# Adapter and expert kernel on eight cores: x put into the y banks by ScalarE, the first load on two queues, 12 warm-ups, and the gamma copy moved on ScalarE

## The chip, the cores and the metric

The kernel runs on all 8 cores of one Trainium2 chip. Each core computes its own 8 of the 64 batch entries; the cores exchange nothing. The metric is device time in microseconds of the slowest core. Lower is better.

## What is computed

The input x is 64 sequences of 32 tokens with 128 features. Two layers follow, each added to what came in (cut from the reference):

```python
# layer 0: an adapter chosen by the language id of each sequence, then a layer norm
h = relu(einsum('bsh,bha->bsa', x, W1[lang]) + b1[lang])
y = x + einsum('bsa,bah->bsh', h, W2[lang]) + b2[lang]
normed = (y - mean(y)) * rsqrt(var(y) + 1e-5)
x = x + normed * gamma[lang] + beta[lang]
# layer 1: eight experts and a shared one (F = 512), mixed by gates per sequence
out_e = (silu(x @ Wg[e]) * (x @ Wu[e])) @ Wd[e]
x = x + (1 - sg) * sum_e gate[e] * out_e + sg * out_shared
```

## The kernel before

A core holds 256 tokens (N = 256, two blocks of 128) and features D = 128. All 10 languages' adapters are stacked: the 320 hidden columns go through three hidden banks (KA = 3). A product with the tile away, driven by the tile chosen (which row of the language each token has), pushes the columns of the other languages far below zero, so that the relu removes them.

**Loads.** SyncE (SP) issues one load small_in of 659 columns: x transposed (256), W1 (320) and 83 columns of gates, biases, language ids and shared gates. Then w2_in (192 KB, the adapter's second weight, named w_in in the rows), then the experts' weights, 512 KB of gate and up and 256 KB of down for each of nine experts, expert 1 first. ScalarE's queue issues only tables_in (beta and gamma).

**TensorE (PE)** runs a hand-written order. 16 warm-up products on constants (busy(WARM), L436), a wait for small_in, the hidden products (hidden(i), L443) and push_away(i) (L447), then x into the two y banks by a product with the identity (L459), then the adapter's second product onto them (L469, three parts by two token blocks). The products with the tables for gamma (L477) and beta (L482) and with x (L483) follow, then FILL = 8 products on constants, which stand where PE would wait for the layer norm, then the normalised rows (L490), four more fillers, and the experts: gate (L504 for expert 0, L494 to L496 for the others, where each product is three with high and low parts), up (L515) and down (L541).

**Around it.** ScalarE (ACT) warms its table, makes the relu of hidden banks 0 and 2 (L254), copies gamma (L284) and makes the high parts of the weights (L264, weight_high); VectorE (DVE) makes chosen (L324), the relu of hidden bank 1 (L331), the norm's statistics (L340 to L345), centered (L349), one of the two scaled identities (L353) and the low parts (L365). GpSimd makes the inverse root (L242). All waits are semaphores. Buffers: the y banks are up_ps[1] and gate_ps[2] of PSUM.

The order on ScalarE before the experts is `weight_high(1, 0)`, gamma copy, `weight_high(1, 1)`, scaled identity, x2T copy, x2T_hi, `input_high(1)`, then the silus. `weight_high(1, m)` waits for expert 1's gate and up weights (s_gu1).

Of the kernel before, what the change touches and what calls it, by code (L numbers as in the profile page):

```python
# [10 lines left out]
ACT = mybir.ActivationFunctionType  # L11

P = 128
# [3 lines left out]
CORES = 8  # L17

def adapter_moe(nc, small, w2, tables, gate_up, down, outT):  # L20

# [6 lines left out]
    D, N = outT.shape  # L28
    L, _, _ = tables.shape
    EX, _, F = down.shape  # L30
    E = EX - 1
    KA = w2.shape[1]
    A = QUAD
    LA = L * A
    B = (small.shape[1] - N - LA - KA) // (E + 2)
    S = N // B
    TT = N // P
    KF = F // P
# [7 lines left out]

    NP, NH = 3, 4
    LAG = 2
    WARM, FILL, FILL_COPY = 16, 8, 4

    SPLIT = [4, 5, 8, 9, 12, 13, 14, 15, 16]
    SPLIT_DOWN = sorted({g // HALVES for g in SPLIT})
# [3 lines left out]
    with ctx:  # L56
# [6 lines left out]
        def sem(name):  # L63
            return ctx.enter_context(nc.semaphore(name))
# [3 lines left out]
        gu_hi = sb("gu_hi", [P, EX - 1, 2, F], F32R)  # L68
        gu_lo = sb("gu_lo", [P, EX - 1, 2, F], F32R)

        at = [0, N, N + LA, N + LA + B * E, N + LA + B * E + KA, N + LA + B * E + KA + B, small.shape[1]]
        small_in = sb("small_in", [P, small.shape[1]])
        x_in, w1_in, gates_in, b1_in, lang_bits, shared_in = (small_in[:, a:z] for a, z in zip(at, at[1:]))
        w2_in = sb("w2_in", [P, KA, D])
        tables_in = sb("tables_in", [P, 2, D])
        lang_f = sb("lang_f", [P, B])
        row_i = sb("row_i", [P, 1], I32)
# [5 lines left out]
        ident = sb("ident", [P, P])  # L83
# [34 lines left out]
        hid_ps = [gate_ps[0], gate_ps[1], up_ps[0]]  # L118
        y_ps = [up_ps[1], gate_ps[2]]
# [2 lines left out]
        x2T_ps = [down_ps, spare_ps]  # L122
        assert KA == len(hid_ps) and TT == len(y_ps)

        s_small = sem("s_small")
        s_w2 = sem("s_w2")
        s_tables = sem("s_tables")
        s_gu = [sem(f"s_gu{e}") for e in range(EX)]
# [4 lines left out]
        s_ident = sem("s_ident")  # L133
# [68 lines left out]

        @block.sync
        def _(sp):
            sp.dma_start(small_in[:, :], small).then_inc(s_small, 16)
            sp.dma_start(w2_in[:, :, :], w2).then_inc(s_w2, 16)

            def load_gate_up(e):
                sp.dma_start(gu_raw[:, e, :, :], gate_up[e]).then_inc(s_gu[e], 16)

            def load_down(e):
                sp.dma_start(dn_raw[:, e, :], down[e]).then_inc(s_dn[e], 16)

# [29 lines left out]

        @block.scalar
        def _(act):
            act.wait_ge(s_zero_tab, 1)
            act.dma_start(tables_in[0:L, :, :], tables).then_inc(s_tables, 16)
            act.wait_ge(s_neg_half, 1)
            nc.scalar.activation(warm[:, :], neg_half[:, 0:1], ACT.Silu)

            act.wait_ge(s_small, 16)
            for i, n in ((0, P), (2, TAIL)):
# [9 lines left out]
            def weight_high(e, m):  # L262
                act.wait_ge(s_gu[e], 16)
                nc.scalar.activation(gu_hi[:, e - 1, m, :], gu_raw[:, e, m, :], ACT.Copy).then_inc(s_whi, 1)  # L264

            def input_high(e):
                act.wait_ge(s_xs, e + 1)
                nc.scalar.activation(xs_hi[:, e, :], xs[:, e, :], ACT.Copy).then_inc(s_xshi, 1)
# [6 lines left out]
            def h_high(g):  # L275
                n = split_half(g)
                act.wait_ge(s_h, g + 1)
                if n >= NS:
                    act.wait_ge(s_down, SPLIT[n - NS] + 1)
                nc.scalar.activation(h_hi[:, n % NS, :], h[:, g % NH, :], ACT.Copy).then_inc(s_hhi, 1)  # L280

            weight_high(1, 0)
            act.wait_ge(s_gamma_ps, 1)
            nc.scalar.activation(gamma_tok[:, :, :].rearrange("p t d -> p (t d)"), gamma_ps[:, 0:TT * D],  # L284
                                 ACT.Copy).then_inc(s_gamma, 1)
            weight_high(1, 1)
            act.wait_ge(s_ident, 1)
            act.wait_ge(s_rstd, 1)
            nc.scalar.activation(diag[:, 1, :], ident[:, :], ACT.Copy, scale=rstd[:, 1:2]).then_inc(s_diag_act, 1)
# [1 line left out]
            nc.scalar.activation(x2T[:, 0:P], x2T_ps[0][:, 0:P], ACT.Copy).then_inc(s_x2T, 1)  # L291
            act.wait_ge(s_x2T, TT)
            nc.scalar.activation(x2T_hi[:, :], x2T[:, :], ACT.Copy).then_inc(s_x2hi, 1)
            input_high(1)
            silu_of(0)
            silu_of(1)
# [134 lines left out]
        def _(pe):  # L431
            filler = nc.const_aps.tensor(1.0, [P, N], BF16)

            def busy(times):
                for _ in range(times):
                    nc.tensor.matmul(fill_ps[:, 0:N], filler[:, 0:P], filler, start=True, stop=True)  # L436

            busy(WARM)

            pe.wait_ge(s_small, 16)  # L440

            def hidden(i):
                nc.tensor.matmul(hid_ps[i][:, 0:N], small_in[:, N + i * P:N + (i + 1) * P], x_in, start=True, stop=False)  # L443

            def push_away(i):

                nc.tensor.matmul(hid_ps[i][:, 0:N], away[:, i, :], chosen[:, :], start=False, stop=True).then_inc(s_hid_ps, 1)  # L447

            hidden(0)
            hidden(1)  # L450
            pe.wait_ge(s_away, 1)
            pe.wait_ge(s_chosen, 1)
# [1 line left out]
            push_away(1)  # L454
            hidden(2)
            push_away(2)
            pe.wait_ge(s_ident, 1)
            for t in range(TT):
                nc.tensor.matmul(y_ps[t][:, 0:D], x_in[:, t * P:(t + 1) * P], ident[:, :], start=True, stop=False)  # L459
            pe.wait_ge(s_w2, 16)  # L460
            for i in range(KA):
                if i == 1:
# [5 lines left out]
                for t in range(TT):  # L468
                    mm = nc.tensor.matmul(y_ps[t][:, 0:D], hid[:, i, t * P:(t + 1) * P], w2_in[:, i, :],  # L469
                                          start=False, stop=i == KA - 1)  # L470
                    if i == KA - 1:
                        mm.then_inc(s_y, 1)

            pe.wait_ge(s_tables, 16)
            pe.wait_ge(s_onehot, 1)
            for t in range(TT):
                mm = nc.tensor.matmul(gamma_ps[:, t * D:(t + 1) * D], onehot[:, t * P:(t + 1) * P], tables_in[:, 1, :],  # L477
                                      start=True, stop=True)
# [98 lines left out]
    return nc  # L577

INPUTS = ["small", "w2", "tables", "gate_up", "down"]  # L580

# [38 lines left out]
```

## Time and profile before

| what | us |
|---|---|
| median of 3 runs (58.14 to 61.66) | 58.24 |
| the profiled execution, its own time | 58.09 |
| its span on the slowest core (core 4) | 56.6 |
| spans of the other cores | 55.5 to 56.5 |
| PE busy / DVE busy / ACT busy on core 4 | 52.2 / 40.7 / 32.7 |

The time counts 1.5 us more than the span, which runs from the first to the last instruction of the core. The rows below are of the profiled execution. A row of the timeline reads: start, duration in us, engine, line, operation, what is written from what, the tile's size, count, and in brackets how long the engine was idle before and what ended it. A PE row of several products ends with the tail of the last one, which the next row overlaps.

### The profile page before, as it was taken

What the parts mean: (1) busy time and instruction counts of PE and PEld (TensorE: products, weight loads), DVE (VectorE), ACT (ScalarE), POOL (GpSimd) and SP (SyncE); (2) the same over time, 40 slices, a digit from 0 to 9 for tenths busy, and PEclk for the clock granted to TensorE, in tenths of its full rate; (3) what the DMA queues carried; (4) which work ended last, traced back from release to release, by engine and by line L of the source; (5) the groups of instructions that cost most, each with busy time, mean ns of one, the idle gap of its engine ahead of it and who ended that gap; (6) DMA issues with size and microseconds to landing.
All of it is one profiled execution on the core that took longest, in us unless ns stands there. A gap on an engine that the chain in (4) does not pass through costs nothing.

```text
span 56.6 us, 1261 instructions; the slowest of 8 cores (55.5 to 56.6 us)
## 1 busy us (share of the span) xinstructions
PE 52.2 (92%) x367; PEld 47.7 (84%) x367; DVE 40.7 (72%) x87; ACT 32.7 (58%) x64; POOL 2.7 (5%) x12
## 2 busy tenths in 40 slices
PE   2998999999999999999999999999999999999900
PEld 2664799967899999999999999999999999997700
DVE  0204464679548998899899699899699999299130
ACT  0073081645874695675986855987939957734000
POOL 3720000400000000000000000000000000000000
PEclk9999999999999999999999999999999999999999
DMA  0499799998798999999400000000000000000002
GB/s 0 47 294 293 180 327 307 287 356 264 240 214 323 409 361 327 290 367 316 184 29 12 0 0 0 0 0 0 0 0 0 0 0 12 0 6 0 0 0 93
DMA packets 3050, 7.83 MB, mean 138 GB/s; under 512 B 346, under 2 KB 612, under 8 KB 3044
## 3 DMA queue, kind: packets, MB, share of 16 engines
q1 hardware_dynamic: 3024, 7.74, 45.7%
q8 instruction: 3, 0.05, 0.3%
q14 instruction: 3, 0.02, 0.1%
q10 hardware_dynamic: 20, 0.01, 0.1%
HBM read 7.62 MB, written 0.13 MB: 137 GB/s over the span
## 4 chain that ended last, share of the span: by engine, by line
PE 86%; DMA 7%; issue 1%; DVE 1%; DVEq 0%
PE down_ps L541 14%; PE gate_ps L494 7%; PE gate_ps L495 7%; PE gate_ps L496 7%; DMA small_in<-in_small 7%; PE up_ps L494 6%; PE up_ps L496 6%; PE up_ps L495 6%; PE down_ps L494 4%; PE down_ps L496 4%; PE down_ps L495 4%; PE gate_ps L504 3%; PE gate_ps L443 3%; PE up_ps L515 3%; PE gate_ps L436 2%; PE gate_ps L469 1%
## 5 line engine op out<-in xcount | busy, mean ns | idle before, releaser
L260 ACT ACTIVATE silu<-gate_ps 128x512 f32<-128x512 f32 x18 | 10.8, 598 | 9.0 <-PE gate_ps L496 8.6
L369 DVE TENSOR_TENSOR h<-up_ps,silu 128x512 f32<-128x512 f32 (+1 forms) x18 | 12.1, 673 | 4.5 <-ACT silu L260 2.9
L365 DVE TENSOR_TENSOR gu_lo<-gu_raw,gu_hi 128x512 fp32r<-128x512 f32 x16 | 10.9, 686 | 0.0
L494 PE MATMUL gate_ps<-x2T_hi,gu_hi 128*128 128x256 f32 x32 | 10.7, 334 | 0.0
L264 ACT ACTIVATE gu_hi<-gu_raw 128x512 fp32r<-128x512 f32 x16 | 9.8, 622 | 0.0
L541 PE MATMUL down_ps<-h,dn_raw 128*128 128x256 f32 x36 | 9.2, 379 | 0.0
L495 PE MATMUL gate_ps<-x2T_hi,gu_lo 128*128 128x256 f32 x32 | 9.0, 280 | 0.0
L496 PE MATMUL gate_ps<-x2T_lo,gu_hi 128*128 128x256 f32 x32 | 8.9, 279 | 0.0
L496 PE MATMUL up_ps<-xs_lo,gu_hi 128*128 128x256 f32 x31 | 8.7, 281 | 0.0
L494 PE MATMUL up_ps<-xs_hi,gu_hi 128*128 128x256 f32 x31 | 8.7, 281 | 0.0
L495 PE MATMUL up_ps<-xs_hi,gu_lo 128*128 128x256 f32 x31 | 8.7, 279 | 0.0
L541 PEld LDWEIGHTS down_ps<-h,dn_raw 128*128 128x128 f32 x36 | 6.2, 190 | 0.5
L495 PEld LDWEIGHTS gate_ps<-x2T_hi,gu_lo 128*128 128x128 f32 x32 | 6.1, 190 | 0.2
L494 PEld LDWEIGHTS gate_ps<-x2T_hi,gu_hi 128*128 128x128 f32 x32 | 6.1, 189 | 0.2
L436 PE MATMUL gate_ps<-const-bfloat16-1.0 128*128 128x256 bf16 x28 | 5.2, 354 | 1.1 <-PEq L573 1.1
L388 DVE TENSOR_TENSOR h_lo<-h,h_hi 128x512 fp32r<-128x512 f32 x9 | 6.1, 683 | 0.0
L280 ACT ACTIVATE h_hi<-h 128x512 fp32r<-128x512 f32 x9 | 5.6, 623 | 0.9 <-DVE h L369 0.9
L496 PEld LDWEIGHTS gate_ps<-x2T_lo,gu_hi 128*128 128x128 f32 x32 | 6.1, 189 | 0.0
L496 PEld LDWEIGHTS up_ps<-xs_lo,gu_hi 128*128 128x128 f32 x31 | 5.8, 188 | 0.0
L494 PEld LDWEIGHTS up_ps<-xs_hi,gu_hi 128*128 128x128 f32 x31 | 5.8, 188 | 0.0
L495 PEld LDWEIGHTS up_ps<-xs_hi,gu_lo 128*128 128x128 f32 x31 | 5.8, 188 | 0.0
L494 PE MATMUL down_ps<-h_hi,dn_hi 128*128 128x256 f32 x18 | 5.2, 290 | 0.0
(92 smaller groups left out, 77.5 us busy)
## 6 DMA issues: line engine op xcount, KB each, us to landing
gu_raw<-in_gate_up SPq DMA_DIRECT2D x9, 512.0 KB, 12.7
dn_raw<-in_down SPq DMA_DIRECT2D x9, 256.0 KB, 14.6
small_in<-in_small SPq DMA_DIRECT2D x1, 329.5 KB, 3.7
w_in<-in_w SPq DMA_DIRECT2D x1, 192.0 KB, 4.0
outT<-result SPq DMA_DIRECT2D x1, 128.0 KB, 1.8
tables_in<-in_tables ACTq DMA_DIRECT2D x1, 10.0 KB
```

What stands on the lines that cost most here:

```text
L260: nc.scalar.activation(silu[:, g % NP, :], gate_ps[g % NP][:, :], ACT.Silu).then_inc(s_silu, 1)
L264: nc.scalar.activation(gu_hi[:, e - 1, m, :], gu_raw[:, e, m, :], ACT.Copy).then_inc(s_whi, 1)
L280: nc.scalar.activation(h_hi[:, n % NS, :], h[:, g % NH, :], ACT.Copy).then_inc(s_hhi, 1)
L365: nc.vector.tensor_tensor(gu_lo[:, e - 1, m, :], gu_raw[:, e, m, :], gu_hi[:, e - 1, m, :].bitcast(F32), ALU.subtract).then_inc(s_wlo, 1)
L369: nc.vector.tensor_tensor(h[:, g % NH, cols], up_bank(g, k)[:, cols], silu[:, g % NP, cols], ALU.mult).then_inc(s_h, 1)
L388: nc.vector.tensor_tensor(h_lo[:, n % NS, :], h[:, g % NH, :], h_hi[:, n % NS, :].bitcast(F32), ALU.subtract).then_inc(s_hlo, 1)
L436: nc.tensor.matmul(fill_ps[:, 0:N], filler[:, 0:P], filler, start=True, stop=True)
L443: nc.tensor.matmul(hid_ps[i][:, 0:N], small_in[:, N + i * P:N + (i + 1) * P], x_in, start=True, stop=False)
L494: nc.tensor.matmul(ps, a_hi, b_hi, start=first, stop=False)
L495: nc.tensor.matmul(ps, a_lo, b_hi, start=False, stop=False)
L496: return nc.tensor.matmul(ps, a_hi, b_lo, start=False, stop=last)
L541: mm = nc.tensor.matmul(down_ps[:, 0:N], dn_raw[:, e, d], h[:, g % NH, k * N:(k + 1) * N], start=g == 0 and k == 0, stop=g == G - 1 and k ...
```

## The change

- The single first load becomes three. SP loads first_in (x transposed and the first 128 columns of W1, 384 columns, 192 KB) and then xtok_in (x with tokens on the partitions, 128 KB, a copy of x that was not loaded before); ScalarE's queue loads small_in (the remaining 275 columns, 137.5 KB) ahead of the tables. w2_in and the experts' weights follow xtok_in on SP.
- PE makes 12 warm-ups instead of 16 and then one 128-column product on constants into each y bank, which opens the accumulation. ScalarE overwrites the two banks with x from xtok_in, two copies of 128 by 128. The two identity products of L459 go; before the second adapter product PE waits for s_base.
- hidden(0) waits for first_in alone, hidden(1) for small_in.
- On ScalarE the gamma copy stands ahead of `weight_high(1, 0)`, and `weight_high(1, 1)` stands behind x2T_hi.

```diff
-            sp.dma_start(small_in[:, :], small).then_inc(s_small, 16)
+            sp.dma_start(first_in[:, :], first).then_inc(s_first, 16)
+            sp.dma_start(xtok_in[:, :, :], xtok).then_inc(s_xtok, 16)
             sp.dma_start(w2_in[:, :, :], w2).then_inc(s_w2, 16)
...
+            act.dma_start(small_in[:, :], small).then_inc(s_small, 16)
             act.wait_ge(s_zero_tab, 1)
...
+            act.wait_ge(s_xtok, 16)
+            for t in range(TT):
+                act.wait_ge(s_warm, t + 1)
+                nc.scalar.activation(y_ps[t][:, 0:D], xtok_in[:, t, :], ACT.Copy).then_inc(s_base, 1)
...
-            weight_high(1, 0)
             act.wait_ge(s_gamma_ps, 1)
...
-            weight_high(1, 1)
+            weight_high(1, 0)
...
+            weight_high(1, 1)
             input_high(1)
...
-    WARM, FILL, FILL_COPY = 16, 8, 4
+    WARM, FILL, FILL_COPY = 12, 8, 4
...
+            for t in range(TT):
+                nc.tensor.matmul(y_ps[t][:, 0:D], filler[:, 0:P], filler[:, 0:D], start=True, stop=False).then_inc(s_warm, 1)
+
+            pe.wait_ge(s_first, 16)
...
+            hidden(0)
             pe.wait_ge(s_small, 16)
-            pe.wait_ge(s_ident, 1)
-            for t in range(TT):
-                nc.tensor.matmul(y_ps[t][:, 0:D], x_in[:, t * P:(t + 1) * P], ident[:, :], start=True, stop=False)
+            pe.wait_ge(s_base, TT)
```

TensorE before, from the warm-ups to the second adapter product:

```order
L436 MATMUL gate_ps<-const-bfloat16-1.0 128x256 x16
L443 MATMUL gate_ps<-small_in 128x256 [waits s_small]
L443 MATMUL gate_ps<-small_in 128x256
L447 MATMUL gate_ps<-chosen,away 128x256 [waits s_away,s_chosen]
L447 MATMUL gate_ps<-chosen,away 128x256
L443 MATMUL up_ps<-small_in 128x256
L447 MATMUL up_ps<-chosen,away 128x256
L459 MATMUL up_ps<-ident,small_in 128x128 [waits s_ident]
L459 MATMUL gate_ps<-ident,small_in 128x128
L469 MATMUL up_ps<-w_in,hid 128x128 [waits s_w2,s_hid]
```

And TensorE in the same place now:

```order
L452 MATMUL gate_ps<-const-bfloat16-1.0 128x256 x12
L456 MATMUL up_ps<-const-bfloat16-1.0 128x128
L456 MATMUL gate_ps<-const-bfloat16-1.0 128x128
L462 MATMUL gate_ps<-first_in 128x256 [waits s_first]
L462 MATMUL gate_ps<-first_in,small_in 128x256 [waits s_small]
L466 MATMUL gate_ps<-chosen,away 128x256 [waits s_away,s_chosen]
L466 MATMUL gate_ps<-chosen,away 128x256
L462 MATMUL up_ps<-first_in,small_in 128x256
L466 MATMUL up_ps<-chosen,away 128x256
L487 MATMUL up_ps<-w_in,hid 128x128 [waits s_base,s_w2,s_hid]
```

Four warm-ups and the two identity products are gone, two short openers and the wait for s_base are new, and the load waited for first is the smaller one.

ScalarE before, from its first load to the high part of x2T:

```order
L247 DMA tables_in<-in_tables 10x256 [waits s_zero_tab]
L249 ACTIVATE warm<-neg_half 128x1 [waits s_neg_half]
L254 ACTIVATE hid<-gate_ps,small_in 128x256 [waits s_small,s_hid_ps]
L254 ACTIVATE hid<-up_ps,small_in 64x256 [waits s_hid_ps]
L264 ACTIVATE gu_hi<-gu_raw 128x512 [waits s_gu1]
L284 ACTIVATE gamma_tok<-up_ps 128x256 [waits s_gamma_ps]
L264 ACTIVATE gu_hi<-gu_raw 128x512 [waits s_gu1]
L289 ACTIVATE diag<-ident,rstd 128x128 [waits s_ident,s_rstd]
L291 ACTIVATE x2T<-down_ps 128x128 [waits s_x2T_ps]
L293 ACTIVATE x2T_hi<-x2T 128x256 [waits s_x2T]
```

And ScalarE in the same place now:

```order
L256 DMA small_in<-in_small 128x275
L258 DMA tables_in<-in_tables 10x256 [waits s_zero_tab]
L260 ACTIVATE warm<-neg_half 128x1 [waits s_neg_half]
L265 ACTIVATE up_ps<-xtok_in 128x128 [waits s_xtok,s_warm]
L265 ACTIVATE gate_ps<-xtok_in 128x128 [waits s_warm]
L270 ACTIVATE hid<-gate_ps,small_in 128x256 [waits s_small,s_hid_ps]
L270 ACTIVATE hid<-up_ps,small_in 64x256 [waits s_hid_ps]
L299 ACTIVATE gamma_tok<-up_ps 128x256 [waits s_gamma_ps]
L280 ACTIVATE gu_hi<-gu_raw 128x512 [waits s_gu1]
L304 ACTIVATE diag<-ident,rstd 128x128 [waits s_ident,s_rstd]
L306 ACTIVATE x2T<-down_ps 128x128 [waits s_x2T_ps]
L308 ACTIVATE x2T_hi<-x2T 128x256 [waits s_x2T]
```

The two copies into the y banks stand ahead of the first relu, and the gamma copy is no longer behind a wait for expert 1's weights.

## Rows read from the trace of the kernel before

**Rows 1.** The page: busy time of PE, and the chain's shares by engine.

```profile
PE 52.2 (92%) x367; PEld 47.7 (84%) x367; DVE 40.7 (72%) x87; ACT 32.7 (58%) x64; POOL 2.7 (5%) x12
...
PE 86%; DMA 7%; issue 1%; DVE 1%; DVEq 0%
```

**Rows 2.** Spans of three of the eight cores, and mean granted clock.

```profile
core 0: 55.5 us, clock 1.000
...
core 4: 56.6 us, clock 1.000
...
core 6: 56.5 us, clock 1.000
```

**Rows 3.** Chain of waits on core 4, its beginning: start, duration, what.

```profile
1.06 3.70 DMA small_in<-in_small
4.76 0.14 issue
```

**Rows 4.** Timeline of PE on core 4.

```profile
1.10 3.57 PE L436 MATMUL gate_ps<-const-bfloat16-1.0 128*128 128x256 bf16 x16 [1.10 <-PEq L573]
4.89 1.89 PE L443 MATMUL gate_ps<-small_in 128*128 128x256 f32 x4 [0.23 <-DMA small_in<-in_small]
6.62 0.38 PE L447 MATMUL gate_ps<-chosen,away 128*128 128x256 bf16 x2
...
7.27 0.27 PE L447 MATMUL up_ps<-chosen,away 128*128 128x256 bf16 x1
7.38 0.39 PE L459 MATMUL up_ps<-ident,small_in 128*128 128x128 f32 x2
...
7.83 0.39 PE L469 MATMUL up_ps<-w_in,hid 128*128 128x128 f32 x2
...
9.17 0.61 PE L477 MATMUL up_ps<-tables_in,onehot 128*128 128x128 f32 x4
...
10.51 1.05 PE L436 MATMUL gate_ps<-const-bfloat16-1.0 128*128 128x256 bf16 x8
11.69 0.46 PE L490 MATMUL down_ps<-diag,centered 128*128 128x128 f32 x2
```

**Rows 5.** Hidden products of cores 0, 4, 6: ns min/median/max, first and last start.

```profile
L443 PE MATMUL gate_ps<-small_in x4: 379/380/673, 4.5 to 5.5; 128*128 128x256 f32 x4
...
L443 PE MATMUL gate_ps<-small_in x4: 477/634/767, 4.9 to 6.3; 128*128 128x256 f32 x4
...
L443 PE MATMUL up_ps<-small_in x2: 380/422/464, 6.8 to 7.1; 128*128 128x256 f32 x2
```

**Rows 6.** Timeline of ACT on core 4.

```profile
4.51 0.20 ACT L249 ACTIVATE warm<-neg_half 128x1 f32<-128x1 f32 x1
6.99 0.47 ACT L254 ACTIVATE hid<-gate_ps,small_in 128x256 f32<-128x256 f32 x1 [2.28 <-PE gate_ps L447]
...
9.87 0.38 ACT L284 ACTIVATE gamma_tok<-up_ps 128x256 f32<-128x256 f32 x1 [1.15 <-PE up_ps L477]
...
12.25 0.28 ACT L291 ACTIVATE x2T<-down_ps 128x128 f32<-128x128 f32 x1 [0.60 <-PE down_ps L490]
```

**Rows 7.** Timeline of DVE on core 4.

```profile
5.13 0.35 DVE L324 TENSOR_SCALAR chosen<-lang_f,row_f 128x256 bf16<-128x256 f32 x1
...
7.11 0.48 DVE L331 TENSOR_SCALAR hid<-gate_ps,small_in 128x256 f32<-128x256 f32 x1 [0.86 <-PE gate_ps L447]
...
11.26 0.28 DVE L353 TENSOR_SCALAR diag<-ident,rstd 128x128 f32<-128x128 f32 x1 [0.28 <-POOL rstd L242]
```

**Rows 8.** Loads on core 4: when issued, and KB and us from issue to landing.

```profile
1.45 0.61 ACTq L247 DMA_DIRECT2D tables_in<-in_tables  x1
1.49 0.42 SPq L206 DMA_DIRECT2D w_in<-in_w  x1
...
small_in<-in_small SPq DMA_DIRECT2D x1, 329.5 KB, 3.7
w_in<-in_w SPq DMA_DIRECT2D x1, 192.0 KB, 4.0
```

**Rows 9.** Waits on core 1: engine, line, waited for: us in total, times, longest.

```profile
ACT gu_hi L264 <- DMA gu_raw<-in_gate_up: 2.0, 1, 2.0
...
DVE centered L349 <- ACT gamma_tok L284: 0.9, 1, 0.9
...
PE down_ps L490 <- DVE diag L353: 0.5, 1, 0.5
```

More of the change, by code:

```diff
@@ L17, with adapter_moe @@
 CORES = 8
-def adapter_moe(nc, small, w2, tables, gate_up, down, outT):
+def adapter_moe(nc, first, small, xtok, w2, tables, gate_up, down, outT):
     D, N = outT.shape
@@ L34, in adapter_moe @@
     LA = L * A
-    B = (small.shape[1] - N - LA - KA) // (E + 2)
+    B = (small.shape[1] - (LA - P) - KA) // (E + 2)
     S = N // B
@@ L69, in adapter_moe @@
         gu_lo = sb("gu_lo", [P, EX - 1, 2, F], F32R)
-        at = [0, N, N + LA, N + LA + B * E, N + LA + B * E + KA, N + LA + B * E + KA + B, small.shape[1]]
+        at = [LA - P, LA - P + B * E, LA - P + B * E + KA, LA - P + B * E + KA + B, small.shape[1]]
         small_in = sb("small_in", [P, small.shape[1]])
-        x_in, w1_in, gates_in, b1_in, lang_bits, shared_in = (small_in[:, a:z] for a, z in zip(at, at[1:]))
+        gates_in, b1_in, lang_bits, shared_in = (small_in[:, a:z] for a, z in zip(at, at[1:]))
+        first_in = sb("first_in", [P, N + P])
+        x_in = first_in[:, 0:N]
+        xtok_in = sb("xtok_in", [P, TT, D])
         w2_in = sb("w2_in", [P, KA, D])
@@ L123, in adapter_moe @@
         assert KA == len(hid_ps) and TT == len(y_ps)
+        s_first = sem("s_first")
         s_small = sem("s_small")
+        s_xtok = sem("s_xtok")
+        s_warm = sem("s_warm")
+        s_base = sem("s_base")
         s_w2 = sem("s_w2")
@@ L438, in _ @@
             busy(WARM)
-            pe.wait_ge(s_small, 16)
+            for t in range(TT):
+                nc.tensor.matmul(y_ps[t][:, 0:D], filler[:, 0:P], filler[:, 0:D], start=True, stop=False).then_inc(s_warm, 1)
+            pe.wait_ge(s_first, 16)
             def hidden(i):
-                nc.tensor.matmul(hid_ps[i][:, 0:N], small_in[:, N + i * P:N + (i + 1) * P], x_in, start=True, stop=False)
+                w1 = first_in[:, N:N + P] if i == 0 else small_in[:, (i - 1) * P:i * P]
+                nc.tensor.matmul(hid_ps[i][:, 0:N], w1, x_in, start=True, stop=False)
             def push_away(i):
@@ L449, in _ @@
             hidden(0)
+            pe.wait_ge(s_small, 16)
             hidden(1)
@@ L472, in _ @@
                         mm.then_inc(s_y, 1)
+            pe.wait_ge(s_ident, 1)
             pe.wait_ge(s_tables, 16)
@@ L577, in build_program @@
     return nc
-INPUTS = ["small", "w2", "tables", "gate_up", "down"]
+INPUTS = ["first", "small", "xtok", "w2", "tables", "gate_up", "down"]
 def kernel(**inputs):
@@ L612 @@
         rows = [np.broadcast_to(v, (P, v.shape[-1])) for v in everywhere]
-        arrays = {"small": np.concatenate([a["x"][own].reshape(per * S, D).T, w1, *rows], axis=1), **common}
+        arrays = {"first": np.concatenate([a["x"][own].reshape(per * S, D).T, w1[:, 0:P]], axis=1),
+                  "small": np.concatenate([w1[:, P:], *rows], axis=1), **common}
+        arrays["xtok"] = a["x"][own].reshape(per * S // P, P, D).transpose(1, 0, 2)
         in_maps.append({f"in_{name}": np.ascontiguousarray(arrays[name]) for name in INPUTS})
```

## The prediction

> **What bounds the kernel now.** I read the spans of the cores first, then the page's busy times and chain, then the start of the chain and the timelines of core 4, the slowest. PE is busy 92% and carries 86% of the chain [rows 1]. Behind the first load PE has no long wait on core 4, so what this change can move lies between the start and the adapter's second product; from there on the stream of the experts is as long as before, and it starts earlier or later by what happens here. The chain starts with the load of small_in, issued at 1.06 and landed at 4.76, and 0.14 of issue [rows 3]. The first hidden product starts at 4.89; the warm-ups had ended before it [rows 4].
>
 So the slowest core is one whose clock rises late, and I work there.
>
> **The first load and the warm-ups.** PE waited for 329.5 KB and now waits for 192 KB. How much earlier does that land? small_in landed at 4.76, and w_in, 192 KB behind it in the same queue, at 1.49 + 4.0 = 5.5 [rows 3, 8]: 192 KB cost 0.74, so the 137.5 KB taken off cost 0.53 if nothing took their place. But small_in now runs beside it from ScalarE's queue. The ends are 0 (the two loads share everything and land together) and 0.53 (the new load has the engines to itself). I take 0.33: SP issues at once, while a load's issue from ScalarE took 0.61 against 0.42 from SP [rows 8], so first_in should be mostly ahead. It lands near 4.43 and PE starts near 4.56.
>
> The Trainium skill (DMA: Bandwidth & Descriptors, Issuing engines are not separate DMA queues) says that loads begun on several engines run on the same 16 DMA engines and interleave, and that only issue time is saved. By that rule alone the landing gain is at the end of 0, and it is the second rival below. No run shown yet has two large loads beside each other.
>
> Four warm-ups less take 4 x 0.21 off and two 128-column openers put 2 x 0.11 back: PE's constants end at about 4.47 - 0.86 + 0.22 = 3.83, ahead of 4.43. So the fewer warm-ups cost and gain nothing directly on core 4; they only keep the queue clear for the earlier landing.
>
> From 4.56 the four hidden instructions run at the low clock: 0.13 extra for the first, as now, plus 4 x 0.43 = 1.84, and push_away(0) starts at 6.40, against 6.62 [rows 4]. Of the 0.33 only 0.22 is left, since the last instruction had been partly fast. Does small_in hold it up? With the same bytes ahead of it as before it should land near 4.8; hidden(1) wants it at 5.4, and chosen, ready 0.72 after the landing now (5.13 + 0.35 - 4.76) [rows 3, 7], would be there at 5.5, wanted at 6.4. It has 0.6 us in hand.
>
> **The identity products.** They took 7.38 to 7.83, 0.45 us of PE [rows 4]. They covered the relu, and what is late next is hid: ScalarE starts its relu 0.37 after push_away(0) (6.62 to 6.99) and takes 0.47 [rows 4, 6]. An engine's result reaches PE 0.15 later: DVE ends diag at 11.54, PE starts at 11.69 [rows 4, 7]. I use 0.45 instead of 0.37, as push_away(0) is now at the low clock. The adapter's second product starts at 6.40 + 0.45 + 0.47 + 0.15 = 7.47, against 7.83 [rows 4]: **0.36 us earlier**. The last push_away ends near 7.2, so PE then idles about 0.25 where it had none. DVE's relu (7.11 to 7.59) moves along by some 0.2 and is wanted a part later, near 7.9. With no landing gain push_away(0) stays at 6.62 and the start is 7.61, gain 0.22; with 0.53 it is at 6.20, 7.32, gain 0.51. These are the ends of the sum.
>
> **What replaces them.** xtok_in lands behind first_in: 128 KB at 0.74 per 192 KB is 0.5, so near 4.9 to 5.3. ScalarE is free at 4.71 [rows 6]. Two copies of 128 by 128, nearest row x2T at 0.28 each, with twice that as the other end, end between 5.5 and 6.4. The first relu wants ScalarE at 6.85, the s_base wait ends long before 7.47. I cost it at nothing; if xtok_in came 1 us late the relu and all behind it would slip by half of that. w_in slips 0.5 to 6.0, wanted at 7.47: nothing.
>
> **ScalarE's order.** On core 4 gamma's copy starts at 9.87, right behind its product, so the move gives nothing there [rows 6]. On core 1 expert 1's weights came late: ScalarE sat 2.0 in front of weight_high, DVE waited 0.9 for gamma and PE 0.5 at L490 [rows 9]. That core gains 0.5, but core 1 is not the slowest. The new 128 KB delay all weights by up to 0.5, so without the move more cores would meet this wait; with it the delay has no one to hurt. weight_high(1, 1) behind x2T_hi delays the first silu by some 0.2; DVE's first product waits for the up products of expert 0, which end later than that, so I cost it at nothing.
>
> **The sum.** Between the second adapter product and L490 the same chain of statistics stands, 2.5 us from 9.17 to 11.69 [rows 4], and moves as one. So core 4 gains 0.36: 56.6 becomes 56.2. By the same steps core 6 gains a bit more, since all its instructions there were slow. The profiled execution's time was 58.09; 58.09 - 0.36 = **57.7 us**. The median of the runs shown is 58.24, 0.15 above the profiled one, so the change from the median reads as 0.5, about 1%. A measurement of this kernel can tell some 2% from no change.
>
> **Rivals.**
> 1. *The clock rises later, slower than before.* The engine's idle time ahead of the first hidden product grows. Now the constants end at 4.47 and PE starts at 4.89, 0.42; then it is 3.83 to 4.56, 0.73, and a second pause of 0.25 stands in front of the adapter's second product. For it: the rise comes when PE has worked for a while, and it came between 5.0 and 7.0 on different cores [rows 5]. Against it: core 4 had 0.42 of idle and rose at 6.5, in the middle. If on some core the rise slips past the adapter's second product, its 12 instructions (7.83 to 9.17, 1.34) take 1.34 more [rows 4], less the gain of 0.36: +1.0, 59.1. If a rise of 7.0 slips by the 2.0 by which the cores differ, half of that is lost, +0.6, 58.7. It decides only if one late core is hit, since the slowest core counts. The Trainium skill (TensorE: Matmul & The Clock Gate, What's actually happening) ties the clock to how busy PE was recently, and that speaks for this rival. Chance 0.15.
> 2. *No gain from the landing.* The two loads share the DMA engines evenly, first_in lands at 4.76. Gain 0.22, 57.9. For it: 16 engines, one memory. Against it: the engines take work in the order in which it comes, as w_in landed behind small_in [rows 8]. Chance 0.22.
> 3. *The change does not pay at all.* xtok_in's 128 KB, not loaded before, delays the weights so that the wait for expert 0's weights, hidden now, ends last at the first gate product. No wait there is seen on core 4 now. 58.1. Chance 0.06.
> 4. *More than the sum.* The first load's time shrinks in proportion to its bytes, since its packets start slowly: 3.70 x 137.5 / 329.5 = 1.5 at the utmost, cut by the constants' end at 3.83. PE starts near 3.9, push_away(0) near 5.8; the last push_away then ends near 7.0 and the gain is 0.8: 57.3. Chance 0.09.
>
> The forecast, 57.6 to 57.8, has 0.48.
>
> **Range and chances.** Low end 57.2, just under rival 4. The high end holds rivals 2 and 3 and the cheaper half of rival 1: 58.8. Outside remain some 0.04 below and 0.09 above. Faster by over 2% would be below 57.1: 0.07, the far side of rival 4. Slower by over 2% is above 59.4: 0.05, the clock late on a core that is late anyway. Within 2%: 0.88.
>
> **What would show it.** On the slowest core of the changed kernel: first_in landing near 4.4 and small_in near 4.8; four slow hidden instructions; the second adapter product starting near 7.5 with an idle of about 0.25 ahead of it, ended by ScalarE's relu and not by the copies into the y banks; L490's counterpart starting near 11.3; no wait of DVE for gamma on any core. Wrong would be: slow instructions (0.43 apart) beyond 7.2 on any core, which is rival 1; first_in landing with small_in at 4.76, rival 2; the first expert product waiting for gu_raw, rival 3; or a slowest core that is slow for a reason outside the first 12 us.

## The result, and the profile after

| | before | after |
|---|---|---|
| median of 5 runs each | 58.24 us | 58.93 us |
| lowest to highest | 58.14 to 61.66 | 58.68 to 63.74 |
| the profiled execution | 58.09 | 58.89 |
| its slowest core | core 4, 56.6 | core 7, 57.4 |

The ratio is 1.010, with a 95% interval of 1.0071 to 1.013. The changed kernel is 1% slower, where 57.7 was forecast. The median lies 0.13 above the top of the range. From one profiled execution to the other the time went up by 0.80 (58.09 to 58.89), where 0.36 less was worked out. In some executions here, and in most of those of the experiments below, for the kernel before too, some cores show a granted clock near 0.87 and the whole time is near 63.

The page of the changed kernel, busy times and the chain's shares:

```profile
PE 52.6 (92%) x361; PEld 48.1 (84%) x361; DVE 40.8 (71%) x87; ACT 33.1 (58%) x66; POOL 2.7 (5%) x12
...
PE 87%; DMA 6%; issue 1%; DVE 1%; DVEq 0%
```

This is core 7, the slowest now. Beside core 4 before [rows 1], PE has 6 instructions fewer and is busy 0.4 longer. The same products took more time somewhere. The spans of the cores, of which the slow end counts:

```profile
core 3: 56.6 us, clock 1.000
core 4: 57.0 us, clock 1.000
...
core 6: 55.2 us, clock 1.000
core 7: 57.4 us, clock 0.999
```

The fastest core went from 55.5 to 55.2 and the slowest from 56.6 to 57.4 [rows 2]. So the change gives something on some cores and takes something on others. Core 7 comes first. Timeline of PE on core 7 after (columns as in rows 4):

```profile
3.72 0.31 PE L456 MATMUL gate_ps<-const-bfloat16-1.0 128*128 128x128 bf16 x1
4.74 1.19 PE L462 MATMUL gate_ps<-first_in 128*128 128x256 f32 x2 [0.71 <-DMA first_in<-in_first]
5.72 1.06 PE L462 MATMUL gate_ps<-first_in,small_in 128*128 128x256 f32 x2
6.57 0.63 PE L466 MATMUL gate_ps<-chosen,away 128*128 128x256 bf16 x2
7.00 1.06 PE L462 MATMUL up_ps<-first_in,small_in 128*128 128x256 f32 x2
7.85 0.42 PE L466 MATMUL up_ps<-chosen,away 128*128 128x256 bf16 x1
8.06 0.64 PE L487 MATMUL up_ps<-w_in,hid 128*128 128x128 f32 x2
...
9.60 0.39 PE L487 MATMUL up_ps<-w_in,hid 128*128 128x128 f32 x2
...
10.05 0.61 PE L496 MATMUL up_ps<-tables_in,onehot 128*128 128x128 f32 x4
...
12.57 0.46 PE L509 MATMUL down_ps<-diag,centered 128*128 128x128 f32 x2
```

The last push_away takes 0.42 here and 0.27 in [rows 4]: that row alone tells the clock, 0.42 at the low level (1.2 GHz) and 0.27 at the high one (2.4 GHz). All hidden products and the first adapter products are slow; the rise comes near 9.4, against 6.5 on core 4 before. PE idled 0.71 ahead of the first hidden product, against 0.23. What was foreseen is there too: first_in landed at 4.60 and the products followed at once. But the adapter product starts at 8.06 and the tables' at 10.05, where [rows 4] has 7.83 and 9.17. The latter is 0.88 later, and 57.4 is 0.8 more than 56.6. Core 7 did not wait for w_in at all.

Core 4 tells another story. Timeline of PE on core 4 after:

```profile
3.87 0.83 PE L462 MATMUL gate_ps<-first_in 128*128 128x256 f32 x2
...
4.97 0.38 PE L466 MATMUL gate_ps<-chosen,away 128*128 128x256 bf16 x2
...
5.62 0.27 PE L466 MATMUL up_ps<-chosen,away 128*128 128x256 bf16 x1
8.32 0.46 PE L487 MATMUL up_ps<-w_in,hid 128*128 128x128 f32 x2 [2.42 <-DMA w_in<-in_w]
```

Here first_in came early, PE had no idle time before it, and the clock rose early. push_away(0) stands at 4.97 against 6.62 [rows 4], so 1.65 us were won; then PE stood 2.42 in front of the adapter's second weight. The loads of core 4 after (KB, and us from issue to landing), and when SP issued w_in and the first expert's weights:

```profile
gu_raw<-in_gate_up SPq DMA_DIRECT2D x2, 512.0 KB, 8.3
...
first_in<-in_first SPq DMA_DIRECT2D x1, 192.0 KB, 2.7
w_in<-in_w SPq DMA_DIRECT2D x1, 192.0 KB, 6.1
small_in<-in_small ACTq DMA_DIRECT2D x1, 137.5 KB, 2.9
xtok_in<-in_xtok SPq DMA_DIRECT2D x1, 128.0 KB, 3.3
```

```profile
1.95 0.42 SPq L216 DMA_DIRECT2D w_in<-in_w  x1
2.42 0.91 SPq L219 DMA_DIRECT2D gu_raw<-in_gate_up  x2
```

The expert's weights on core 4 before:

```profile
1.96 0.90 SPq L209 DMA_DIRECT2D gu_raw<-in_gate_up  x2
```

So a load of 512 KB is issued 0.47 behind w_in in both kernels (w_in was issued at 1.49 before [rows 8]). What differs is what lies ahead of w_in.

w_in lands at 1.95 + 6.1 = 8.05, where it was 1.49 + 4.0 = 5.49 [rows 8]: 2.56 later. By core its time from issue to landing is 5.3, 5.4, 4.4, 5.7, 6.1, 4.2, 4.3 and 4.1, against 3.5, 3.3, 3.8, 3.6, 4.0, 3.3, 3.4 and 3.7 before. PE waits for it 2.4 on core 4, 1.8 on core 3 and 0.2 to 0.3 on cores 0, 1 and 6. No core shows DVE waiting for gamma.

So there are two theories. **Clock**: the four warm-ups that were taken off leave PE idle ahead of the first hidden product, and on cores where the load comes late the clock rises 2 to 3 us later. **Bytes**: the 128 KB of xtok_in push w_in into a crowd of loads, and its tail comes when PE wants it. The rival to both: **order**, w_in merely stands behind xtok_in in SP's queue and could stand ahead of it.

### The profile page after: what moved, and what is told of

It is laid out like the page before. It is cut to its first block, busy times and chain, and to the rows that moved or that the text cites. A ratio compares the mean times of both kernels' runs of the same rounds, so it can differ in the third digit from the quotient of the medians.

```text
span 57.4 us, 1258 instructions; the slowest of 8 cores (55.2 to 57.4 us)
## 1 busy us (share of the span) xinstructions
PE 52.6 (92%) x361; PEld 48.1 (84%) x361; DVE 40.8 (71%) x87; ACT 33.1 (58%) x66; POOL 2.7 (5%) x12
## 4 chain that ended last, share of the span: by engine, by line
PE 87%; DMA 6%; issue 1%; DVE 1%; DVEq 0%
PE down_ps L560 14%; PE gate_ps L513 7%; PE gate_ps L514 7%; PE gate_ps L515 6%; PE up_ps L513 6%; PE up_ps L515 6%; PE up_ps L514 6%; DMA first_in<-in_first 6%; PE down_ps L513 4%; PE down_ps L515 4%; PE down_ps L514 4%; PE gate_ps L462 4%; PE gate_ps L523 3%; PE up_ps L534 3%; PE gate_ps L452 2%; PE up_ps L487 2%
## 5 line engine op out<-in xcount | busy, mean ns | idle before, releaser
L452 PE MATMUL gate_ps<-const-bfloat16-1.0 128*128 128x256 bf16 x24 | 4.4, 343 | 1.1 <-PEq L592 1.1
## 6 DMA issues: line engine op xcount, KB each, us to landing
small_in<-in_small ACTq DMA_DIRECT2D x1, 137.5 KB, 3.8
```

## The experiments

I compare the spans of single cores whose granted clock was above 0.96, over all executions, with those of the kernel before on the same chip. The number in brackets behind a median is how many cores it is taken over. What a trace shows (late cores, waits, landings) is from one profiled execution each. A core is called late where its last push_away is at the low clock (0.42, once 0.33, instead of 0.27). A line with "after" edits the changed kernel, one with "before" the kernel before.

**Four warm-ups back** (after):

```diff
-    WARM, FILL, FILL_COPY = 12, 8, 4
+    WARM, FILL, FILL_COPY = 16, 8, 4
```

> The changed kernel with 16 warm-ups instead of 12, nothing else. The constants then end at about 4.47 + 0.22 = 4.69 instead of 3.83, so PE is never idle for 0.9 us ahead of the first hidden product. Theory C (PE's idle time lets its clock rise late on some core): no core rises after about 7.2 us and the granted clock of every core reads 1.000; but the wait for w_in of up to 2.4 us stays, so about 58.6 us, ratio to the kernel before 1.000 to 1.008. Theory L (only the late w_in counts): as the changed kernel, ratio 1.01, late clock or not. If neither: a core still rises at 9 us with no idle ahead of it.

Measured: ratio of whole executions to before 1.0008 (0.9936 to 1.008), all of them with cores near 0.86. Single cores: median 56.25 (24 of them) beside 56.00 before. No core was late. PE still waited for w_in, 1.3 on core 1, 1.7 on core 5 and 0.3 on core 6. The clock part is gone, the bytes part stays.

**w2 ahead of xtok on SP** (after), alone and with 16 warm-ups:

```diff
-            sp.dma_start(xtok_in[:, :, :], xtok).then_inc(s_xtok, 16)
             sp.dma_start(w2_in[:, :, :], w2).then_inc(s_w2, 16)
+            sp.dma_start(xtok_in[:, :, :], xtok).then_inc(s_xtok, 16)
```

> The changed kernel with SP's loads in the order first_in, w_in, xtok_in. Theory L: w_in lands at 5 to 5.5 us on all cores, nobody waits for it; what sets the time is then the core whose clock rises late, 57.2 to 57.4 us of span as core 7 in the changed kernel, so 58.6 to 58.9 us, ratio 1.005 to 1.01. If late w_in alone made it slower: 57.8 us, ratio 0.992. xtok_in lands 1 us or so later; if it is as late as w_in was (up to 8.2 us) the wait for s_base replaces the wait for w_in and nothing is gained.

> Both edits: 16 warm-ups and w_in ahead of xtok_in. If theories C and L together are the whole loss, both waits go and the gain of the removed identity products shows: 57.9 to 58.1 us, ratio 0.993 to 0.998. The first hidden product starts near 4.7, no earlier than before, so only about 0.2 us is left of the 0.36 forecast. If xtok_in takes w_in's place as the late load: ratio 1.00 to 1.01.

Measured: 56.85 (34 cores) and 56.55 (14), both beside 56.00. Two cores of the first were late, none of the second. Waits on core 5 of the kernel with the order alone (us in total, times, longest):

```profile
ACT up_ps L265 <- DMA xtok_in<-in_xtok: 3.2, 1, 3.2
...
PE up_ps L487 <- ACT hid L270: 2.1, 1, 2.1
```

Now xtok_in is the late one. ACT stands in front of the copies, the relu stands behind them, and PE waits for the relu. Whichever load comes last has the tail, so order falls. The forecast had named this chain ("if xtok_in came 1 us late the relu and all behind it would slip"), for the wrong load.

**12 warm-ups in the kernel before:**

```diff
-    WARM, FILL, FILL_COPY = 16, 8, 4
+    WARM, FILL, FILL_COPY = 12, 8, 4
```

> The kernel before with 12 warm-ups instead of 16, nothing else. PE then idles from 3.62 to about 4.9 us, 1.2 us, where it was at most 0.42. Theory C: on some cores the clock rises after 8 us, the slowest span goes to 57.5 to 58, the time to 59 to 59.7 us, ratio 1.013 to 1.025, and some cores read a granted clock below 1. If idle time ahead of the first product doesn't matter: ratio 0.999 to 1.001, since the load is what the first product waits for.

Measured: single cores 57.40 (26) beside 56.00. The ratio of whole executions is 1.0216 (1.0084 to 1.0348), but every one of them had cores near 0.86, so the single cores are the evidence. Three of eight cores were late. Timeline of PE on core 2:

```profile
4.84 2.04 PE L443 MATMUL gate_ps<-small_in 128*128 128x256 f32 x4 [1.02 <-DMA small_in<-in_small]
...
7.96 0.42 PE L447 MATMUL up_ps<-chosen,away 128*128 128x256 bf16 x1
...
8.80 0.39 PE L469 MATMUL up_ps<-w_in,hid 128*128 128x128 f32 x2
```

The number of warm-ups alone does it, with nothing else of the change: an idle time of 1.02 instead of 0.23 [rows 4], and the second adapter product at 8.80 instead of 7.83.

**The 128 KB alone** (before, with a load that nothing reads):

```diff
+            sp.dma_start(xtok_in[:, :, :], xtok).then_inc(s_xtok, 16)
             sp.dma_start(w2_in[:, :, :], w2).then_inc(s_w2, 16)
```

> The kernel before with one load more, 128 KB of xtok between small_in and w_in on SP, that nothing reads. Theory L (a load of the adapter that comes third in line lands late, since it is still on its way when the experts' loads start): w_in lands at 6.5 to 8.3 us instead of 5.5, PE waits for it 1 to 2 us on two or three cores ahead of the second adapter product, ratio 1.003 to 1.01. Rival (128 KB cost only their 0.5 us of stream): w_in lands at about 6.0 and no PE wait for it, ratio 1.000.

Measured: 63.39 (63.24 to 63.56) beside 62.86; single cores 56.30 (10) beside 56.00. PE waited for w_in 0.8 on core 4 and 0.7 on core 6. All eight cores now show the wait of [rows 9]. Waits on core 1:

```profile
ACT gu_hi L267 <- DMA gu_raw<-in_gate_up: 2.4, 1, 2.4
...
DVE centered L352 <- ACT gamma_tok L287: 1.3, 1, 1.3
...
PE down_ps L493 <- DVE diag L356: 1.0, 1, 1.0
```

The bytes cost in two places: at w_in, and at gamma behind expert 1's weights. The gamma move, which the change also makes, covers the second.

**The experts' loads held until w_in has landed** (after):

```diff
+            sp.wait_ge(s_w2, 16)
             load_gate_up(1)
```

> The changed kernel in which SP waits for w_in to land before it issues the first expert load. Theory L by contention with the core's own expert loads: w_in lands at 5.5 to 6 us on every core and PE's wait for it is gone; but the weights come later, expert 0's at 12 us or later, so PE may wait at the first expert product and the time is 59 to 60 us. Rival (the lateness comes from the other cores or from the load itself): w_in still lands at 7 to 8 us on some cores.

Measured: w_in landed 4.0 to 4.8 after its issue on all cores, mean 4.39, against 4.1 to 6.1, mean 4.94. So the tail beyond 4.8 comes from expert loads in flight beside it. It is not the whole: the mean was 3.58 in the kernel before, and on core 1, where the first products were early, PE still waited for w_in. Its landing and PE's wait on core 1:

```profile
w_in<-in_w SPq DMA_DIRECT2D x1, 192.0 KB, 4.8
```

```profile
PE up_ps L488 <- DMA w_in<-in_w: 1.2, 1, 1.2
```

The kernel itself is worse (57.35 beside 56.00): on seven of the eight cores PE waited 0.2 to 1.2 for expert 0's weights, and ACT waited up to 2.4 for weights to split.

**The gamma order alone, and the split with it** (before, 16 warm-ups, identity products kept):

```diff
-            weight_high(1, 0)
             act.wait_ge(s_gamma_ps, 1)
...
-            weight_high(1, 1)
+            weight_high(1, 0)
...
+            weight_high(1, 1)
             input_high(1)
```

> The kernel before with ScalarE's new order alone (gamma copy ahead of expert 1's weight split). On the cores on which expert 1's weights land after 9 us DVE waited up to 0.9 us for gamma and PE 0.5; these waits go. Theory (a small true gain, hidden in the changed kernel by the rest): the late cores gain up to 0.5 us, ratio 0.996 to 1.000. Rival (the move is without effect, since the slowest core is never one of these): 1.000, and if the later weight_high(1, 1) matters: above 1.002.

> The kernel before with the first load split over both queues and ScalarE's new order; identity products and 16 warm-ups stay, no xtok load. w_in is again second on SP. Theory: first_in lands at 3.7 to 4.4 us, w_in at about 5.5, no wait for w_in; PE starts at 4.47 on most cores, right behind its constants, no late clock; gain 0.1 to 0.3 us on the slow cores, ratio 0.993 to 0.998. Rival (the split gives nothing, the late clock sets the slowest core whatever the start): 0.999 to 1.001.

Measured: 55.90 and 55.75 beside 56.00 (36 and 44 cores). Neither had a late core. The second adds to the edit above:

```diff
-            sp.dma_start(small_in[:, :], small).then_inc(s_small, 16)
+            sp.dma_start(first_in[:, :], first).then_inc(s_first, 16)
...
+            act.dma_start(small_in[:, :], small).then_inc(s_small, 16)
```

**The changed kernel on another chip**, no edit:

> The changed kernel once more, beside the versions below on one chip, for a second sample of eight cores. Theories C and L: PE waits for w_in on three or more cores, up to 2 us; at least one core whose first hidden product starts after 4.6 us keeps the low clock past 8 us; slowest undisturbed core 57 to 57.5 us of span, ratio 1.005 to 1.013. If neither shows on these eight cores and the ratio is 1.01 all the same, the cause is elsewhere.

Measured: 63.55 beside 62.79, single cores 56.75 (36) beside 56.05. One core late, and PE waited for w_in 1.0 to 1.8 on three others. Both mechanisms came again.

**xtok on ScalarE's queue** (after, 16 warm-ups):

```diff
-            sp.dma_start(xtok_in[:, :, :], xtok).then_inc(s_xtok, 16)
...
             act.dma_start(small_in[:, :], small).then_inc(s_small, 16)
+            act.dma_start(xtok_in[:, :, :], xtok).then_inc(s_xtok, 16)
```

> The changed kernel with 16 warm-ups and the xtok load moved to ScalarE's queue, between small_in and the tables, so that w_in is second on SP again. Theory L by the place in line: w_in lands at 5 to 5.5 us, no PE wait for it; xtok_in, second on its own queue, lands before 6 us, so the wait for s_base is hidden as well: ratio 0.993 to 0.998, the best of the versions with the ScalarE copies. Rival (the bytes count, not the place: 650 KB ahead of the experts' weights instead of 522 KB): one of w_in and xtok_in lands after 7 us on some cores and PE waits, ratio 1.00 to 1.01.

Measured: single cores 56.90 (48) beside 56.05, 0.85 slower. w_in took 3.6 to 6.6 from issue and xtok_in 3.8 to 6.8, and on cores 0, 2, 5 and 6 both took over 5. So it is the bytes, and not the queue that carries them. Its whole time, though, was 60.78 beside 62.79; the last section comes back to that.

**The split without the gamma order** (before):

> The kernel before with the first load split over both queues, nothing else (16 warm-ups, identity products, old order on ScalarE). Theory: part of the gain of the split with the gamma order, first hidden product at 4.5 to 4.7 us on all cores instead of up to 4.9; undisturbed cores 0.1 to 0.2 us below those of the kernel before, ratio 0.996 to 1.000, with DVE still waiting for gamma on cores with late weights. Rival: all of that version's gain came from the gamma order, then 1.000 here.

> The split first load with ScalarE's new order a second time, as a check of the best version: undisturbed cores 0.2 to 0.3 us below those of the kernel before, ratio 0.993 to 0.998; nobody waits for w_in or gamma. Rival: the first result was chance, 1.000.

The edit of the first is the last diff above without the gamma order; the second repeats the pair. Measured: 56.40 (18) and 55.70 (40) beside 56.05. Waits on core 4 of the split alone:

```profile
ACT gu_hi L268 <- DMA gu_raw<-in_gate_up: 2.7, 1, 2.7
...
DVE centered L353 <- ACT gamma_tok L288: 1.5, 1, 1.5
...
PE down_ps L496 <- DVE diag L357: 1.2, 1, 1.2
```

An earlier start of the adapter with weights that land no earlier turns into the gamma wait. Without the move the split pays nothing here; that rests on 18 cores.

**The change without xtok's load** (after), with 12 and with 16 warm-ups. The y banks are filled from first_in, which holds x with the features on the partitions, so y is not the reference's here; the copies, their shapes and all that follows are the same.

```diff
-            sp.dma_start(xtok_in[:, :, :], xtok).then_inc(s_xtok, 16)
...
-            act.wait_ge(s_xtok, 16)
+            act.wait_ge(s_first, 16)
...
-                nc.scalar.activation(y_ps[t][:, 0:D], xtok_in[:, t, :], ACT.Copy).then_inc(s_base, 1)
+                nc.scalar.activation(y_ps[t][:, 0:D], first_in[:, t * P:(t + 1) * P], ACT.Copy).then_inc(s_base, 1)
```

> The changed kernel without the xtok load: ScalarE copies columns of first_in (x with the features on the partitions, so the values of y are not the reference's) into the y banks, with the same shapes and waits. 12 warm-ups. Only the late clock is left of the two causes. Theory: nobody waits for w_in; if the late clock is the larger part of the loss, some cores keep the low clock past 8 us and the slowest undisturbed core is 57 to 57.5; ratio 1.00 to 1.005. If the load was the larger part: ratio 0.99 to 0.995.

> The same without the xtok load (y filled from first_in, not the reference's values), and with 16 warm-ups: both causes taken away. This is the change as the forecast saw it, split load, no identity products, copies by ScalarE, gamma first. Theory: undisturbed cores 0.3 to 0.6 us below those of the kernel before, ratio 0.990 to 0.996, and better than the split with the gamma order alone (-0.3 us) by about 0.2 us, which is what the identity products are worth behind the relu. Rival: the relu hides them altogether, no better than that version.

Measured with 12: median 55.90 (40) beside 55.95, but one core in ten above 57.7 (56.6 before). Cores 4 and 6 were late. In the one execution in which every core was above 0.96 the whole time was 59.42, beside 57.98 in the one such of the kernel before. PE on core 4:

```profile
4.65 1.19 PE L459 MATMUL gate_ps<-first_in 128*128 128x256 f32 x2 [0.61 <-DMA first_in<-in_first]
...
7.77 0.42 PE L463 MATMUL up_ps<-chosen,away 128*128 128x256 bf16 x1
7.98 0.63 PE L484 MATMUL up_ps<-w_in,hid 128*128 128x128 f32 x2
```

Measured with 16: median 55.60 (30 cores) beside 55.95, none above 56.5, no wait for any load. PE on core 0:

```profile
4.68 1.17 PE L459 MATMUL gate_ps<-first_in 128*128 128x256 f32 x2
...
6.44 0.38 PE L463 MATMUL gate_ps<-chosen,away 128*128 128x256 bf16 x2
...
7.10 0.27 PE L463 MATMUL up_ps<-chosen,away 128*128 128x256 bf16 x1
7.43 0.46 PE L484 MATMUL up_ps<-w_in,hid 128*128 128x128 f32 x2
```

On this core the two rows stand where the forecast had them, at 6.40 and 7.47, and the median gain is 0.35 where 0.36 was worked out. That both agree so closely is partly luck: the first product starts here behind 16 warm-ups at 4.68 and not at 4.56, and on the other cores the adapter product starts anywhere from 6.49 to 7.62. In whole time the versions with 12 and 16 stand at 62.37 and 62.59 beside 63.03; there the cores near 0.86 are the slowest, so these times do not show the late ones.

**Split and gamma order with 12 warm-ups** (before):

> The best version so far (split load, gamma order, identity products) with 12 warm-ups instead of 16. PE's constants end at 3.6 us and it idles up to 1 us. Theory C: late clocks on cores where first_in lands after 4.3; undisturbed cores' worst spans 57.5 to 58, 0.5 to 1 us above the version with 16; ratio 1.005 to 1.015. Rival: the earlier landing makes the idle short enough: 0.995.

Measured: median 56.15 (34), one core in ten above 57.9, beside 55.95 and 56.6. Cores 1 and 4 were late, with 1.15 and 0.70 idle ahead of their first product; the one execution with every core above 0.96 took 59.37, beside 57.98. Taking warm-ups off costs without the copies too.

**Once more the pair without xtok, and the change:**

> The split first load with ScalarE's new order, 16 warm-ups and the identity products, a third time, for a comparison with the kernel before in whole executions. Theory: 0.2 to 0.3 us faster, ratio 0.994 to 0.997; no last push_away at the low clock on any core, no wait for w_in or gamma. Rival: no difference that can be measured, 0.998 to 1.002.

> The changed kernel a third time, on the same chip as the version before it in this call: ratio 1.007 to 1.013 if the first comparison holds, a wait for w_in of over 1 us on at least one core, and with a chance of two in three a core that keeps the low clock past 8 us.

Measured: the pair 55.90 (40 cores) beside 56.00, with a tail (one in ten above 58.1) that its profile, where no core was late, doesn't explain; in whole time 62.90 beside 63.02. The changed kernel 56.85 (30), 63.91 in whole time, two cores late and six waiting for w_in, up to 2.5. Over three runs the pair stands 0.30, 0.35 and 0.10 below the kernel before on single cores. That it beats it in whole executions is not shown.

## Why the prediction was wrong

Two terms that the prediction put at nothing were not nothing. One is the four warm-ups ("the fewer warm-ups cost and gain nothing directly on core 4"): on core 7, the slowest of the profiled execution, the clock rose late. The other is the place of w_in behind xtok_in ("w_in slips 0.5 to 6.0, wanted at 7.47: nothing"): on core 4, the second slowest, PE waited 2.42 for it. The two causes side by side, as medians of single cores less those of the kernel before on the same chip, and in brackets the same for the span that one core in ten exceeds:

| | 12 warm-ups | 16 warm-ups |
|---|---|---|
| with xtok's load | +0.70 and +0.85 (+1.3, +1.7) | +0.25 (-0.05) |
| without it | -0.05 (+1.1) | -0.35 (-0.3) |

The entries come from three chips, and the bracketed span is rough: the kernel before alone gives 56.5 to 57.15 for it from one set of runs to the next. The row without the load is the firmest, since both of its runs stand beside the same runs of the kernel before. xtok's load costs 0.6 with 16 warm-ups (+0.25 less -0.35), and with 12 it costs 0.75 to 0.9. Taking four warm-ups off costs mostly in the tail: it adds 1.4 without the load and 1.35 to 1.75 with it to what one core in ten exceeds. With the load a part of the tail is another thing: 2 of 36 and 5 of 30 cores had a mean granted clock of 0.971 and spans of 58.3 to 59.2, which the last section shows; without the load no core of either version did. As the slowest of eight cores counts, the tail decides.

- **The landing.** 4.43 was worked out for first_in. By core it landed 2.7 to 3.5 after its issue at 1.05, mean 3.04, so at 4.09; small_in before landed 2.6 to 3.7 after 1.06, mean 3.30, so at 4.36. The gain is 0.27 on average where 0.33 was taken, near enough; the spread over the cores, 0.8, is three times as wide, and the forecast had none. ScalarE issued small_in at 1.06 in 0.40, as quickly as SP, and not in the 0.61 assumed; it landed 0.2 to 0.3 behind first_in and held nobody up. So the two loads together were complete 3.26 after their issue on average, and the single load of the same 329.5 KB had taken 3.30: the split saved next to nothing in all, and what it gave PE is that first_in is complete ahead of the rest. The Trainium skill (DMA: Bandwidth & Descriptors, Issuing engines are not separate DMA queues) says that loads begun on several engines interleave and that only issue time is saved, and these means agree. That the part waited for lands no earlier, which the prediction took from that rule as its end of 0, does not follow from it.
- **"The fewer warm-ups cost and gain nothing directly on core 4"** is the step that failed on the slowest core, and it was wrong on both sides. They gain where the load is early: on cores 1, 3 and 5 before, the first product stood at 4.46 or 4.47 behind the warm-ups, and cores 3 and 4 after start at 3.92 and 3.87. They cost where it is late, by the clock. On core 7 the adapter product starts at 8.06 and not at 7.47, 0.59 late: 0.17 of that was there at push_away(0) (6.57 instead of 6.40), the rest is hidden(2) and the last push_away at the low clock. Then the adapter's products take 1.99 (8.06 to 10.05) and not 1.34, 0.65 more. The forecast's 56.2 and these 1.24 are the 57.4 measured.
- **The identity products and the copies.** From push_away(0) to the adapter product 1.21 before [rows 4]; 1.07 was worked out and 0.99 and 1.00 measured on the two cores after that waited for nothing and had the high clock (6.09 to 7.08 on core 2, 5.87 to 6.87 on core 5). The copies are hidden whenever xtok_in is in time; ACT waited for it up to 1.2 and PE not at all. Right.
- **"w_in slips 0.5 to 6.0, wanted at 7.47: nothing"** is the step that failed on cores 3 and 4. Its landing slipped by 1.8 on average (1.49 + 3.58 to 1.95 + 4.94), up to 2.56. The 0.5 was the price of 128 KB from the spacing of small_in and w_in, the two loads at the head of the queue before; 0.46 of the slip lies already in its issue (1.95 less 1.49). With the experts' loads held it landed at 1.96 + 4.39 = 6.35 on average, 1.3 later than before, so most of the slip is the bytes ahead of it; the loads behind it add 0.55 on average (4.94 less 4.39) and the tail beyond 4.8. Before, a 512 KB load came as close behind w_in, and it took 4.0 at most. That splits the slip by one profile on another chip, so the shares are rough. And w_in is wanted earlier than 7.47 on the very cores where first_in is early: 4.97 + 1.0 = 6.0 on core 4, so there its slack was nearly zero. I had worked it out on one core with one landing.
- **Rival 1** came in, on the slowest core. Its price of 58.7 to 59.1 holds the 58.93 measured, in part by luck: it counted up to 1.34 in the adapter's products, where 0.65 was lost, and nothing ahead of them, where 0.59 was. Its chance of 0.15 was too low. The argument against it was one core of the kernel before, with 0.42 from the end of the last warm-up's share of PE (4.47) to the first product; the row itself, which counts the tail of that warm-up as busy, says 0.23 [rows 4]. That core says nothing of the longer idle time of the new kernel: 0.73 was worked out, and on core 7 it was 4.74 - 3.83 = 0.91, or 0.71 by its row. Over all profiles with 12 warm-ups, 14 of 64 cores were late, at least one in each of the eight; of those with 16, none of 88. With eight cores a chance of one in five each is no small chance. The executions without a trace leave some doubt about the none: the kernel before, with 16, has 9 of 214 cores with spans of 57.5 to 58.4 at a clock above 0.96, and nothing shows why. The idle time that the row of the first hidden product shows was 0.59 to 1.34 on the 14; 6 cores with 0.64 to 1.21 were not late, and no core with less than 0.59 was. What decides between the 14 and the 6 is open. That the Trainium skill (TensorE: Matmul & The Clock Gate, What's actually happening) ties the clock to how busy PE was recently agrees with these rows.
- **Rival 3** named a right cause, xtok's 128 KB, at the wrong place: no core of the changed kernel waited for an expert's weights in its first 20 us, and PE waited for w_in on five.
- **The gamma order** gives nothing by itself (55.90 beside 56.00, within what the spread of these medians allows) and protects: with the split alone DVE waits up to 1.5 and PE up to 1.2. Right.

Were the clock of core 7 not late, core 4 with its wait for w_in would have set the time: 57.0 + 1.5 = 58.5 by estimate, in the range but still slower than before. How far each cause goes in the median of whole executions can't be told finer than this, because the two fall on different cores of one execution and only the slowest shows.

## What to carry to other kernels

Price a load that is slipped in at the head of a queue by where the next one then lands among the bulk loads, and compare that with when the earliest core wants it, not with when the slowest one does. Warm-up products are cover for a load that varies: size them by the core on which it lands last, since idle time before the first product moves the clock's rise by 2 to 3 us on some cores, and the slowest core counts. The move of x from TensorE to ScalarE won 0.2 here and its load cost 0.6 to 0.9, so count the load that such a move needs as part of its price.

## What the runs showed of the hardware

- A core's clock can fall back after it rose. PE of core 5 in the kernel with xtok on ScalarE's queue, and that core's span and clock:

```profile
6.74 0.27 PE L466 MATMUL up_ps<-chosen,away 128*128 128x256 bf16 x1
9.49 0.76 PE L487 MATMUL up_ps<-w_in,hid 128*128 128x128 f32 x2 [2.48 <-ACT hid L270]
10.04 0.64 PE L487 MATMUL gate_ps<-w_in,hid 128*128 128x128 f32 x2
```

```profile
core 5: 59.5 us, clock 0.971
```

After 2.48 idle the adapter products take 0.64 where they take 0.39 at the high level, and the mean granted clock is 0.971. The wait costs twice. The length of the wait alone does not decide it: waits of 2.53 and 2.03 on cores 2 and 5 of the changed kernel's third run were followed by 0.63 and 0.60 (0.971 both), while its core 4 waited 2.05, core 4 of its first run 2.42 and core 0 of the kernel above 2.85, and all three kept 0.39.

- That same kernel never showed the clock of 0.86: in 6 executions, 48 cores, all were above 0.96, while the kernel before, on the same chip, had 38 of 88 cores near 0.86, some in each of its 11 executions. Its time was 60.78 beside 62.79 although its undisturbed cores are 0.85 slower. Why is open; no run here tells it apart.
- The loads issued last before the bulk have the tail. w_in's 192 KB took 3.0 to 4.9 from issue to landing with first_in alone ahead of them on SP and small_in beside it, and 3.9 to 6.6 with xtok_in's 128 KB ahead as well. On ScalarE's queue the 128 KB did not spare it (3.6 to 6.6).
